# Pass 0's down projection: transposes spread between int32 loads, four conversions of each quarter placed after the scalings

### What does this kernel compute?

```python
def _qlinear(x, wq, scale):
    W = (wq.astype(jnp.float32) - ZERO_POINT) * scale[:, None]
    return jnp.einsum('bsd,hd->bsh', x, W)
...
x = x + _L0_attn_ref(_layernorm(x, axis=-1), L0_attn_B, L0_attn_C, L0_attn_D)
# _L0_ffn_ref: x has 2048 columns, the hidden width is 5632
gate = jax.nn.silu(_qlinear(x, wq_gate, s_gate))
up = _qlinear(x, wq_up, s_up)
x = x + _qlinear(gate * up, wq_down, s_down)
```

### What does the change do?

In SyncE's program the eight transposing loads no longer stand ahead of the load of tile 5. One of them follows each of the loads of tiles 14, 17, 20, 23, 26, 29, 32 and 35. In VectorE's program the conversions that precede the scalings of quarter s end at tile 11s+12 and no longer at tile 11s+16; those of tiles 11s+13 to 11s+16 come behind the scalings. GpSimd's stores take the same new order against its adds.

```diff
@@ -484,12 +484,12 @@
                 e.dma_start(out=LQD[j - 2][:], in_=wdi[j]).then_inc(lqd_in[j - 2], 16)
             e.wait_ge(h2_out[0], h2_val(NT - 2))
             e.wait_ge(h2_out[1], h2_val(NT - 1))
-            for g in range(GT):
-                load_h2(1, g)
             for j in range(5, ND):
                 i = (j - 2) % 3
                 e.wait_ge(d_converted, j - 2)
                 e.dma_start(out=LQD[i][:], in_=wdi[j]).then_inc(lqd_in[i], 16)
+                if j in range(14, 14 + 3 * GT, 3):
+                    load_h2(1, (j - 14) // 3)
 
             for k in range(3):
                 e.wait_ge(down_done, tile_done(ND - 5 + 2 * k))
@@ -1239,9 +1239,8 @@
                 for j in range(2, 6):
                     d_convert(j)
                 for s in range(SL):
-                    for j in range(11 * s, 11 * s + 11):
-                        if j + 6 < ND:
-                            d_convert(j + 6)
+                    for j in range(max(11 * s + 2, 6), min(11 * s + 13, ND)):
+                        d_convert(j)
                     if s == SL - 1:
                         t1_sum(1)
                         t2_sum(1)
@@ -1395,7 +1394,7 @@
             for j in range(6):
                 store_down(j)
             for s in range(SL):
-                for j in range(11 * s + 6, min(11 * s + 17, ND)):
+                for j in range(max(11 * s + 2, 6), min(11 * s + 13, ND)):
                     store_down(j)
                 for g in range(GT):
                     y_add(GT * s + g)
```

### What does the profiler show before the change?

How to read it: one execution, slowest core, us unless ns; L and a number is a source line. 1 busy time by engine, 2 the same in 40 slices (tenths; PEclk the granted TensorE clock), 3 DMA queues, 4 the chain that set the end, 5 groups by cost and what they waited for, 6 DMA issues and landing times.

```text
span 3872.3 us, 51328 instructions; the slowest of 8 cores (3852.6 to 3872.3 us)
## 1 busy us (share of the span) xinstructions
PE 3721.4 (96%) x17136; PEld 1680.8 (43%) x17136; DVE 2013.4 (52%) x3054; ACT 896.3 (23%) x1169; POOL 691.2 (18%) x730
## 2 busy tenths in 40 slices
PE   6699989999979999999999999999999999999998
PEld 3344434444434444444444444444444444444443
DVE  5465546555532237777534355555542655555333
ACT  2333335555510002222210012222200122222000
POOL 6678720000002221111001110000011200000112
PEclk8899999999989999999999999999999999999999
DMA  8568688777789856775246942222468622222656
GB/s 272 163 207 235 189 239 285 261 263 261 262 210 320 282 183 230 237 235 199 88 158 212 239 142 88 87 88 88 142 199 209 206 93 87 88 88 87 205 181 196
DMA packets 321696, 726.41 MB, mean 188 GB/s; under 512 B 137632, under 2 KB 137632, under 8 KB 282912
## 3 DMA queue, kind: packets, MB, share of 16 engines
q1 hardware_dynamic: 259808, 535.36, 45.3%
q10 hardware_dynamic: 39456, 89.72, 7.7%
q0 software_dynamic: 22176, 98.06, 6.3%
HBM read 511.75 MB, written 181.93 MB: 179 GB/s over the span
## 4 chain that ended last, share of the span: by engine, by line
PE 79%; POOL 6%; issue 5%; DMA 4%; SPq 4%; DVE 3%; ACT 0%; POOLq 0%; DVEq 0%; ACTq 0%
PE PS L1472 54%; PE PS L1587 19%; PE PS L1541 6%; SPq L392 3%; POOL TD L1281 2%; POOL XT L1287 2%; DVE BNS L792 2%; DMA LQD<-wdi 1%; DMA GA<-w_img 1%; DMA h_d<-H2T 1%; DMA DBC<-dbc 1%; POOL RSTDT L1303 0%; DMA LQ<-wgi 0%; DMA x_d<-XT 0%; POOL X1S L1337 0%
## 5 line engine op out<-in xcount | busy, mean ns | idle before, releaser
L1472 PE MATMUL PS<-TR,BB 128*128 128x512 f16 x2816 | 666.9, 380 | 6.6 <-ACT TB L718 6.6
L1472 PE MATMUL PS<-TR,SB 128*128 128x512 f16 x2816 | 667.5, 380 | 5.8 <-ACT TA L711 5.8
L1472 PE MATMUL PS<-T,SB 128*128 128x512 f16 x2816 | 665.2, 379 | 2.1 <-DVE T L867 2.1
L711 ACT ACTIVATE TA<-PS 128x512 f32<-128x512 f32 x176 | 104.9, 596 | 1470.8 <-PE PS L1472 1117.6
L1472 PEld LDWEIGHTS PS<-TR,SB 128*128 128x128 f16 x2816 | 275.8, 98 | 340.7 <-issue 10.8
L1472 PEld LDWEIGHTS PS<-TR,BB 128*128 128x128 f16 x2816 | 275.8, 98 | 340.0 <-issue 8.7
L1472 PEld LDWEIGHTS PS<-T,SB 128*128 128x128 f16 x2816 | 275.4, 98 | 334.6 <-issue 2.9
L1337 POOL TENSOR_TENSOR TMP<-TMPB,TMP 128x512 f32<-128x512 f32 x48 | 69.6, 1480 | 1615.7 <-DVE TMPB L1043 1615.7
L1472 PE MATMUL PS<-T,BB 128*128 128x512 f16 x1408 | 333.1, 379 | 0.0
L960 DVE TENSOR_TENSOR TA<-TA,TB 128x512 f32<-128x512 f32 x176 | 123.8, 703 | 401.6 <-ACT TB L718 401.6
L1460 PE MATMUL PS<-WC,SFM 128*128 128x512 bf16 x1024 | 239.0, 396 | 36.0 <-DVE XT L824 23.9
(11 more groups left out here) (110 smaller groups left out, 4048.9 us busy)
## 6 DMA issues: line engine op xcount, KB each, us to landing
BB<-gu_img SPq DMA_DIRECT2D x132, 1024.0 KB, 5.0
RTR<-w_img SPq DMA_DIRECT2D x120, 512.0 KB, 4.5
gu_img<-BB POOLq DMA_DIRECT2D x44, 1024.0 KB, 7.9
LQ<-wui SPq DMA_DIRECT2D x88, 512.0 KB, 4.8
LQ<-wgi SPq DMA_DIRECT2D x84, 512.0 KB, 5.8
LQD<-wdi SPq DMA_DIRECT2D x42, 1024.0 KB, 10.9
x_d<-XT SPq DMA_DIRECT2D x32, 1024.0 KB, 6.0
GA<-w_img SPq DMA_DIRECT2D x63, 512.0 KB, 6.3
```

Of the source, the lines that this page charges most:

```text
L1472: mm = e.matmul(PS[:, bank, :], weights[:, c * 128:(c + 1) * 128], tokens(c), start=(first and c == 0), stop=(c == 7), skip_group_check=no ...
```

### What were the times without the change?

| | us |
|---|---|
| median of 3 runs (lowest, highest) | 3882.34 (3881.6, 3891.69) |
| profiled execution, its own time | 3873.84 |
| its span, slowest core | 3872.3 |
| spans of the 8 cores | 3852.6 to 3872.3 |
| TensorE busy in the span | 3721.4 (96%) |
| VectorE, ScalarE, GpSimd busy | 2013.4, 896.3, 691.2 |
| mean granted TensorE clock, by core | 0.981 to 0.985 of full speed |
| first and last start of a matmul of `down_first` (L1541) | 1102.2, 1443.3 |

### Did it help?

New time over old: 0.9956, so close to no change.

| | before | after |
|---|---|---|
| median of 21 runs, us | 3887.29 | 3870.02 |
| ratio (95% interval) | 1 | 0.9956 (0.9941 to 0.9971) |
| profiled execution: its time; span | 3873.84; 3872.3 | 3859.53; 3858.0 |
| stage `down_first`, mean of the 8 cores (shortest, longest) | 335.8 (330.0, 341.1) | 311.9 (303.4, 322.3) |
| wait for RING in it, mean of the cores (most) | 17.4 (22.1) | 3.8 (11.6) |

The kernel is faster by 0.44%, 17 us. Forecast were 35 us less, 3847 us, with a range that ends at 3862: the direction was right, the size was half. In some executions of every kernel the cores of one die run at a lower granted clock and take longer; the ratios, and the means over executions further down, leave these out.

What follows compares the result with a forecast made beforehand. TensorE was taken to bound `down_first`, at 6.9 us a tile, 303 us against 341. Terms 22.1 + 3 + 9.1 + 3 = 37 us, less 2 for transposes sharing the DMA engines, gave 35 us less: 3847 us, range 3840 to 3862.

Steps and rivals of the forecast that it cites:

- what comes back: In `down_first`, spread transposes add nearly 46 us of DMA queue over some 150, covered by the ring; 2 us taken off.
- The stall at the stage's start: At tile 5 of `down_first`, transposes issued ahead of its load hold TensorE for 22.1 us; the change removes this.
- The waits for the scalings: At each quarter's end in `down_first`, scalings stand behind a waiting conversion; most of 9.1 us of TMP waits is freed.
- The two clock terms of the forecast: TensorE clock losses in `down_first`: 0.85 over 21 us behind tile 5's stall, 0.80 at 1200 to 1217; some 3 us each.
- the ring's five tiles: The ring of loaded tiles in `down_first` holds up to five, 34 us, in hand against the transposes' queue time.
- way to slower: Each transpose holds the load queue 12.7 us: 68 us new stalls against 37 saved, 3913 us; chance of slower 0.02.
- The size of what could be had: `down_first` takes 341 us against 303 for 44 tiles at TensorE's full-clock pace, so 38 us are to be had.
- The sum: Gains in `down_first`: 22.1 for the start stall, 9.1 for TMP waits, 3 and 3 for clock losses: 37 us.

### Why was the forecast right in what the change frees and wrong in what comes back?

**The stall at the stage's start: right.** It was read that the eight transposes ahead of the load of tile 5 caused one stall of 22.1 us on the slowest core. With the transposes left together and only VectorE's order changed, every core still stalls there, 18.1 us in the mean; with only the transposes spread TensorE waits for a converted tile on no core. With the whole change waits for tiles come back, but later in the stage, 3.8 us in the mean and 11.6 at most.

**The waits for the scalings: right.** They were put down to conversions that stand ahead of the scalings. With the new order alone they are 0.0 us on all cores, from 8.9 in the mean, and the stage shortens by 11.9 us. With spread transposes and the old order they grow to 18.6 us. The two clock terms of the forecast, 6 us together, fit too: before, the stage is 32.2 us longer in the mean than one without a wait, of which 26.3 are waits and 5.9 are left for them.

**What comes back: the step that failed.** The forecast took the transposes at their former length, "nearly 46 us of queue over some 150", said that the ring's five tiles would cover it, and took off 2 us. Standing together they hold the queue 3.6 to 4.4 us each (medians of the cores), but each put between int32 loads held it for 16.6 to 20.3 us (medians of the cores, up to 32.4). Eight of them make 133 to 162 us, nearly the whole stretch of 24 tiles, 166 us. On the worst core the loads came at 25.7 us for three tiles against TensorE's 20.7, the ring ran dry on some cores, and new stalls of up to 15 us came back (11.6 for RING, a converted weight tile, and 3.4 for TMP, a scaling, on the worst core). In the mean of the cores 8.3 us of the stage came back, not 2. So the main cause of the missing half is the time for which the spread transposes held the queue of the loads, and the kernel that puts plain copies of the same rows in the same places, and so leaves out the transposing, shows it: they hold the queue 0.7 to 0.95 us each (medians of the cores), the stage takes 304.6 us in the mean instead of 311.9, and the time is 36 us under the kernel before (ratio 0.9907, 0.9879 to 0.9936, from two executions), near the forecast's 35. Two more kernels point to the queue: with the transposes in pairs, which hold it for 88 to 98 us together instead of 133 to 162, the stage takes 308.8 us, and with all of them on ScalarE's queue six cores of eight take 303.5 to 303.7 us without a wait. The forecast had this mechanism only as its way to slower, at 12.7 us a transpose and with loads no faster than TensorE: the hold was longer than that, but on the worst core the three loads of a round mostly went out within 2 to 4 us after it, which made up for most of it.

The Trainium skill says on the page "Advanced Engine Details and Errata", section "X-Bar Transpose (TRN2)", that transposing DMAs are as fast as regular ones. This case differs: for the same 512 KB at the same places the issue was held 19 us for a transpose and 0.7 to 0.95 for a copy, and from issue to landing it was 23.6 to 31.2 us for a transpose and 17.7 to 20.2 for a copy (medians of the cores).

**The size of what could be had: read on one core.** The sum was read from the page's core, whose stage of 341.1 us was the longest of eight; it has 37.5 us over the 303.6 of an unhindered stage, the mean of the cores 335.8 - 303.6 = 32.2. The measured shortening of the mean, 23.9, is these 32.2 less the 8.3 that came back. How much of the forecast's miss in the time is due to this stays open: with plain copies, where nearly all of the 32.2 is had, the slowest core gained 36 us, though from two executions. That those 36 lie so near the forecast's 35 is in part luck.

**From the stage to the time.** The slowest core ends the run, and it is not always the one with the longest stage: in the profile after it was core 4, whose stage is the shortest of all, 303.4 us; it had stood 17.0 us at its first gate products, before the change can act. By core the stages spread over 11 us before (330.0 to 341.1) and over 19 after (303.4 to 322.3). The two profiles are a poor pair for this step, as the profiled execution of the kernel before was a quick one: its cores take 3863.8 us in the mean, and those of six other executions 3867.7 to 3873.8, 3870.5 together. Against these 3870.5 the change gains 20.6 us in the mean of the cores (14 executions), beside 23.9 in the stage. In the same way the new order alone gains 13.0 us (stage 11.9), the spreading alone 10.2 (8.9), pairs 26.2 (27.0) and plain copies 32.0 (31.2), from two to four executions each. So what the stage gains reaches the end, within 3.3 us; that the part behind the stage is 3.7 us longer in the profile after (2430.9 us against 2427.2) is best read as chance of that one quick execution. The slowest core ends 17.7 us above the mean of the cores before, 19.8 after and 14.9 with plain copies: the changed kernel loses 2.1 us there, which leaves 18.5 of the 20.6, near the measured 17.

### What carries over to other kernels?

A transfer that is cheap in a row of its kind can be dear between others. Price a moved DMA by rows where it stands among the traffic that it will meet, and ask for how long it holds the queue that it shares, not only how many bytes it adds. Where a stage's stall is read for a sum, take it on every core: the page's slowest core showed 5 us more than the mean, and the end is set by whichever core fares worst after the change. Compare the mean span of all cores over many executions too: one profile of the kernel before was 6.7 us quicker than the rest. And when loads become late, whatever stands behind them in an engine's order becomes late too: spreading the transposes alone shortened the stage by 8.9 us, and by 12.0 once the scalings stood ahead of the late conversions.

### What did the runs show of the hardware?

- A transposing load of 512 KB held the issuing queue for about 4 us in a row of eight and for 17 to 20 us (medians of the cores) behind int32 loads in flight; a pair held it 23.6 us in the mean of the cores where a single one held it 18.7, so most of the cost comes once a group. A plain copy of the same rows held it 0.7 to 0.95 us (medians of the cores).
- With the transposes on ScalarE's queue, as one, four and three, the stage took 303.5 to 308.3 us on seven of eight cores, but on one core VectorE waited 64.65 us for an int32 load that was in flight for 75.7 us beside four of them, and the stage took 359.8. The Trainium skill says on the page "DMA: Bandwidth & Descriptors", section "Queues, rings and completion order", that both issuing engines feed rings on the same 16 DMA engines. By that, work of one queue can slow the other's, and that core's trace agrees.
- A DMA share of 1.0 does not say how much is moved: 260 GB/s at a share of 1.07 with interleaved transposes on core 0, and 47 GB/s at 1.26 in the 20 us stretch of that long wait, against 331 GB/s in the kernel before, where int32 loads and stores ran without transposes at a share of 1.01.
